# Key and value projections of a cross attention, moved into two earlier joins of a decoder kernel

### Which function is being tuned?

```python
q = split_heads(x @ Wq)                      # 16 heads of 64; x changes with every stage
k, v = split(context @ Wkv)                  # context: an input, [2048 tokens, 256]
k = concat(null_k, split_heads(k)); v = concat(null_v, split_heads(v))
out = softmax(q * 64**-0.5 @ k.T) @ v        # within a sequence
out = layernorm(out @ Wout) * ln_scale + ln_bias
```

### What was edited?

The context is loaded whole into SBUF once and stays there. The keys of cross1 for all quads (32 items of 128 x 512) are made in the join mj on TensorE, copied out by ScalarE and stored to DRAM; at the end of the first cross attention the stores are waited for. In the first block of the causal attention the first quad's keys are loaded back, into a buffer whose other halves GpSimd clears there, and each quad of cross1 loads the keys of the next one. The values of the first two quads are made in the join fj; those of the third and fourth inside cross1, one quad ahead. The first blocks of the attention stages go, their loads and small products move into other blocks, and the quads of the two cross attentions are written out instead of looped over. The core of the diff:

```diff
+class Keys:
+    NQ, NC = NB // QB, 8
+    def __init__(self, nc, ctx, weights, context):
+        self.weights, self.context = weights, context
+        self.dram = nc.dram_tensor("keys_dram", [self.NQ, self.NC, P, QT], F32)
+        self.stage = ctx.enter_context(nc.sbuf_tensor("keys_stage", [P, self.NQ * self.NC, QT], F32))
+        self.stored = ctx.enter_context(nc.semaphore("keys_stored"))
+        self.items = [(n, c) for n in range(self.NQ) for c in range(self.NC)]
+    def product(self, pe, bank, n, c):
+        wk = self.weights.tile[:, :].rearrange("p (k n) -> p k n", k=2)
+        for kc in range(2):
+            ins = pe.matmul(bank, wk[:, kc, c * P:(c + 1) * P], self.context.tile[:, kc, n * QT:(n + 1) * QT], start=(kc == 0), stop=(kc == 1))
+        return ins
+    def keep(self, act, bank, i):
+        return act.copy(self.stage[:, i, :], bank)
+    def store(self, sp, i):
+        n, c = self.items[i]
+        sp.dma_start(self.dram[n, c, :, :], self.stage[:, i, :]).then_inc(self.stored, 16)
+    def wait(self, eng):
+        eng.wait_ge(self.stored, 16 * len(self.items))
...
+class Values:
+    NQ = 2
+    def __init__(self, nc, ctx, weights, context, H, dh):
+        self.weights, self.context, self.H, self.dh = weights, context, H, dh
+        self.tile = ctx.enter_context(nc.sbuf_tensor("values", [P, self.NQ, QB, H, dh + 1], F32))
+        self.items = [(n, b, half) for n in range(self.NQ) for b in range(QB) for half in range(2)]
+    def product(self, pe, bank, n, b, half):
+        at = self.H * self.dh
+        wv = self.weights.W[:, at:3 * at].rearrange("p (k n) -> p k n", k=2)
+        tok = (n * QB + b) * T
+        for kc in range(2):
+            ins = pe.matmul(bank, self.context.tile[:, kc, tok:tok + T], wv[:, kc, half * BANK:(half + 1) * BANK], start=(kc == 0), stop=(kc == 1))
+        return ins
+    def keep(self, act, bank, n, b, half):
+        per = BANK // self.dh
+        return act.copy(self.tile[:, n % self.NQ, b, half * per:(half + 1) * per, 0:self.dh], bank.rearrange("p (h d) -> p h d", d=self.dh))
...
+class KeyHalves:
+    def __init__(self, nc, ctx, keys):
+        self.keys = keys
+        self.tile = ctx.enter_context(nc.sbuf_tensor("key_halves", [P, 16, QT], F32))
+        self.loaded = [ctx.enter_context(nc.semaphore(f"key_halves_in{n}")) for n in range(Keys.NQ)]
+        self.halves = self.tile[:, :, :].rearrange("p (c e) t -> p c e t", e=2)
+    def load(self, sp, n, c):
+        for e in range(2):
+            rows = slice(64 * e, 64 * e + 64)
+            sp.dma_start(self.tile[rows, 2 * c + e, :], self.keys.dram[n, c, rows, :]).then_inc(self.loaded[n], 16)
+    def start(self, sp):
+        for c in range(Keys.NC):
+            self.load(sp, 0, c)
+    def wait(self, eng, n=0):
+        eng.wait_ge(self.loaded[n], 32 * Keys.NC)
+    def clear(self, pool):
+        pool.memset(self.halves[64:128, :, 0, :], 0.0)
+        return pool.memset(self.halves[0:64, :, 1, :], 0.0)
...
-            def schedule(now, before):
+            def schedule(quad, now, before):
                 work = {h: [] for h in range(-1, H + 1)}
                 if now:
                     work[-1] += [("x", 0)]
                 if before:
                     work[-1] += [("y", 0)]
                 if now:
-                    work[-1] += [("k", 0), ("n", 0), ("q", 0)]
-                    work[0] = [("v", b, 0) for b in range(QB)]
+                    work[-1] += [("n", 0), ("q", 0)]
                     for c in range(1, NC):
-                        work[max(0, 2 * c - 3)] += [("k", c)]
                         work[2 * c - 2] += [("q", c)]
-                    for b in range(QB):
-                        work[2 * b + 1] += [("v", b, 1)]
+                    if Values.NQ <= quad + 1 < NB // QB:
+                        for b in range(QB):
+                            for half in range(2):
+                                work[2 * (2 * b + half) % H + (b >= 2)] += [("v", b, half)]
                     for c in range(NC):
...
-        extra = {"cross0": 1, "causal": 0, "cross1": 2}[kind]
-        ctx_loads = 32 if kind == "cross0" else 16
-        kz4 = a["kz"][:, :, :].rearrange("p (c e) t -> p c e t", e=2) if kind == "cross1" else None
-        def load_context(sp, quad):
-            sp.dma_start(ctq[:, :, :], d["ctx"][:, :, bass.ds(quad * QT, QT)]).then_inc(q["ctx_loaded"], 16)
-            if kind == "cross0":
-                sp.dma_start(mrow[:, :], d["mask_r"][bass.ds(quad * QT, QT)].partition_broadcast(P)).then_inc(q["ctx_loaded"], 16)
-        with nc.Block(no_gpsimd_drain=True) as block:
-            @block.sync
-            def _(sp):
-                if kind == "cross0":
-                    sp.dma_start(mcol[:, :], d["mask_t"]).then_inc(q["loaded"], 16)
-                if kind == "cross1":
-                    sp.dma_start(nk[:, :], d["nk"].partition_broadcast(P)).then_inc(q["loaded"], 16)
-                    sp.dma_start(nv[:, 0:dh], d["nv"].partition_broadcast(P)).then_inc(q["loaded"], 16)
-                if KC == 2:
-                    load_context(sp, 0)
-                    sp.wait_ge(q["ctx_loaded"], ctx_loads)
-                if extra:
-                    sp.wait_ge(q["loaded"], 16 * extra)
-                d["weights"].wait(sp)
-            @block.vector
-            def _(dve):
-                dve.memset(a["vo"][:, :, :, dh:dh + 1], 1.0).then_inc(q["init"], 1)
-                if kind == "cross1":
-                    dve.memset(nv[:, dh:dh + 1], 1.0).then_inc(q["init"], 1)
-                    dve.memset(kz4[64:128, :, 0, :], 0.0).then_inc(q["init"], 1)
-                    dve.wait_ge(q["loaded"], 32)
-                    d["weights"].wait(dve)
-                    by_head = lambda t: t.rearrange("p (h d) -> p h d", h=H)
-                    dve.tensor_tensor(by_head(qn[:, :]), by_head(wq), bc(nk[:, :].unsqueeze(1), [P, H, dh]), ALU.mult).then_inc(q["dve_step"], 1)
-                    dve.wait_ge(q["dve_step"], 1)
-                    dve.tensor_reduce(wqn[:, :], by_head(qn[:, :]), AX.X, ALU.add).then_inc(q["init"], 1)
-            @block.gpsimd
-            def _(pool):
-                if kind == "cross1":
-                    pool.memset(kz4[0:64, :, 1, :], 0.0).then_inc(q["init"], 1)
-        s.barrier()
         def run(quad, now, before, more=False):
             norms = (2 if kind == "cross1" else 1) if before else 0
             if kind == "cross1":
-                order, work, at = schedule(now, before)
+                order, work, at = schedule(quad, now, before)
+                a["vo"] = d["values"].tile[:, quad % Values.NQ, :, :, :] if now else None
                 null["at"] = lambda h: at[("n", 0)]
             with nc.Block(no_gpsimd_drain=True) as block:
                 ahead = [] if before else d["ahead"]
-                if KC == 2 and more or ahead:
+                stored = [] if now or kind != "cross0" else [d["stored"]]
+                if kind == "cross1" and more or ahead or stored:
...
+                        for w in stored:
+                            w.wait(sp)
                         for w in ahead:
...
+                        if kind == "cross1" and more:
+                            for c in range(NC):
+                                sp.wait_ge(q["scores_done"], 2 * c + 2)
+                                d["keys"].load(sp, quad + 1, c)
+                            d["keys"].wait(sp, quad + 1)
                         for w in ahead:
                             w.wait(sp)
-                        if not more:
-                            return
-                        if kind == "cross0":
-                            sp.wait_ge(q["d_used"], before + 3)
-                            sp.wait_ge(q["mneg_ready"], 1)
-                        else:
-                            sp.wait_ge(q["a_used"], max(n for w, n in at.items() if w[0] in "kv"))
-                        load_context(sp, quad + 1)
-                        sp.wait_ge(q["ctx_loaded"], ctx_loads)
...
+                                ins = d["values"].product(pe, bank, quad + 1, *w[1:])
...
+                        if kind == "causal" and not before:
+                            d["keys"].clear(pool).then_inc(q["zeroed"], 1)
...
+                        if kind == "causal" and not before and h == 4:
+                            d["null"].wait(dve)
+                            d["null"].project(dve, ch)
...
-        run(0, True, False, KC == 2)
-        if KC == 2:
-            with nc.Fori(1, NB // QB - 1) as quad:
-                run(quad, True, True, True)
-            run(NB // QB - 1, True, True)
+        last = NB // QB - 1
+        run(0, True, False, True)
+        if kind == "causal":
+            with nc.Fori(1, last + 1) as quad:
+                run(quad, True, True)
         else:
-            with nc.Fori(1, NB // QB) as quad:
-                run(quad, True, True)
-        run(NB // QB - 1, False, True)
-def join_phase(nc, k, tag, normf_dram=None):
```

(164 more changed lines are left out.)

35 lines of the change are left out of this document (10 added, 25 removed).

### Where does the old version spend its time?

One profiled execution on the slowest core, in us unless ns is written; L12 is line 12 of the kernel. 1 busy time (PEld: TensorE's weight loads), 2 busy tenths in 40 slices (PEclk: granted clock), 3 DMA queues, 4 the chain that ended last, 5 costly groups with the idle time before them and its releaser, 6 DMA issues. The chain is left out here.

```text
span 2603.4 us, 33090 instructions
## 1 busy us (share of the span) xinstructions
PE 2050.4 (79%) x10471; PEld 1307.6 (50%) x10471; DVE 1948.8 (75%) x3702; ACT 1373.7 (53%) x2435; POOL 1265.9 (49%) x1177
## 2 busy tenths in 40 slices
PE   3888888878888873885898898688979989956653
PEld 1333333333333331773566666478857667744442
DVE  3899999999999997655888886457645544657777
ACT  4777777767777761222555554234434434523655
POOL 2999999999999996004755552100011111110001
PEclk8999999999999997878999999889879999979996
DMA  3444444444344440101000000010000000000000
GB/s 118 147 144 141 144 159 147 141 153 147 137 152 148 145 157 26 34 12 44 1 1 2 5 10 1 0 52 1 0 9 9 3 6 8 1 1 1 1 1 17
DMA packets 44250, 157.94 MB, mean 61 GB/s; under 512 B 3520, under 2 KB 5312, under 8 KB 43840
## 3 DMA queue, kind: packets, MB, share of 16 engines
q1 hardware_dynamic: 44096, 156.07, 17.7%
HBM read 153.96 MB, written 2.10 MB: 60 GB/s over the span
## 5 line engine op out<-in xcount | busy, mean ns | idle before, releaser
L581 POOL TENSOR_TENSOR m_hc<-m_h,m_rows 128x512 f32<-128x512 f32 x512 | 650.1, 1290 | 36.8 <-DVE m_h L524 24.7
L635 PE MATMUL m_ps<-m_hc,ident 128*128 128x512 f32 x1024 | 541.8, 638 | 85.4 <-POOL m_hc L581 67.0
L524 DVE TENSOR_TENSOR_SCAN m_h<-m_dA,m_ps 128x512 f32<-128x512 f32 x336 | 397.7, 1200 | 37.8 <-PE m_ps L651 33.8
L635 PEld LDWEIGHTS m_ps<-m_hc,ident 128*128 128x128 f32 x1024 | 182.0, 199 | 338.3 <-POOL m_hc L581 215.5
L601 ACT ACTIVATE m_dA<-m_dt,m_A 128x508 f32<-128x508 f32 x336 | 235.8, 713 | 73.1 <-DVE m_h L524 71.2
L571 POOL TENSOR_TENSOR m_dBu<-m_dtu,m_rows 128x512 f32<-128x512 f32 x176 | 230.4, 1309 | 2.8 <-POOLq L79 2.8
L524 DVE TENSOR_TENSOR_SCAN m_h<-m_ps,m_dBu 128x512 f32<-128x512 f32 x176 | 213.3, 1212 | 0.5 <-POOL m_dBu L571 0.4
L512 DVE TENSOR_TENSOR m_ps<-m_ps,m_rows 128x512 f32<-128x512 f32 x256 | 178.4, 697 | 16.4 <-PEq L79 3.9
L1203 POOL TENSOR_TENSOR cross_nullpart<-cross_prob,cross_nv 128x260 f32<-128x260 f32 x64 | 40.3, 631 | 299.5 <-DVE cross_osb L835 164.2
L1942 PE MATMUL q_ps<-q_junk,q_bits 128*128 128x256 bf16 x837 | 112.7, 283 | 78.1 <-DVE q_junk L1982 77.3
L812 ACT ACTIVATE cross_prob<-cross_prob 128x516 f32<-128x516 f32 (+1 forms) x96 | 60.7, 632 | 186.4 <-DVE cross_prob L854 186.4
(11 more groups left out here) (351 smaller groups left out, 4824.3 us busy)
## 6 DMA issues: line engine op xcount, KB each, us to landing
m_rows<-m_rows_dram SPq DMA_DIRECT2D x128, 1024.0 KB, 5.2
cross_ctq<-in_ctx SPq DMA_DIRECT2D x8, 512.0 KB, 4.2
w_W<-in_c_w SPq DMA_DIRECT2D x1, 3072.0 KB, 9.6
m_taps<-in_mamba_taps SPq DMA_DIRECT2D x4, 512.0 KB, 7.5
m_Wp<-in_mamba_w SPq DMA_DIRECT2D x4, 443.0 KB, 6.7
f_Wq<-in_f_w SPq DMA_DIRECT2D x2, 768.0 KB, 7.4
f_Wr<-in_f_w SPq DMA_DIRECT2D x2, 580.0 KB, 5.3
X<-in_x SPq DMA_DIRECT2D x1, 1024.0 KB, 4.9
```

Of the source, the lines that this page charges most:

```text
L524: dve.tensor_tensor_scan(h[:, g % H_SLOTS, :], decay_of(g), term_of(g), 0.0, ALU.mult, ALU.add).then_inc(q["scan_done"], 1)
L581: pool.tensor_tensor(hc[:, g % 6, :], h[:, g % H_SLOTS, :], row_of(g, 1), ALU.mult).then_inc(q["hc_done"], 1)
L635: pe.matmul(ps[:, g % MC, :], ident[:, :], hc[:, g % 6, :], start=(i < MC), stop=(i >= NK - MC)).then_inc(q["acc_done"], 1)
```

### How long did it take before?

| | |
|---|---|
| time, median of 3 runs | 2606.21 us (2605.69 to 2607.69) |
| profiled execution: its own time, its span | 2605.17 us, 2603.4 us |
| TensorE matmul, weight load | 79%, 50% of the span |
| VectorE, ScalarE, GpSimd | 75%, 53%, 49% |
| mean granted TensorE clock | 0.912 of full speed |

### Faster or slower?

The kernel now needs 1.1% less time.

The changed kernel takes 2578.18 us (median of 4 runs, 2575.81 to 2583.34) against 2606.81 us, a ratio of 0.9893 with a 95% interval of 0.9880 to 0.9905: 28.6 us less. Its profiled execution took 2583.3 us (span 2580.4), 23.0 less than the profiled span before.

The account below looks back on a forecast made before the run. Prediction: cross1 is bound by TensorE (73.7 of 80 us busy in a typical stretch). 2606 - 74 (cross1) - 8 (set-up) + 28 + 17 (joins) + 3 (null-key product) = 2572 us, range 2552 to 2596.

Parts of the forecast that it names:

- Set-up, "8 us mostly goes": Between the causal attention and cross1: the set-up from 1911.6 to 1920.0 mostly disappears, saving 8 us.
- Savings in cross1, 74 us: In the last cross attention: all four quads lose key matmuls, the first and last also values, saving 74 us.
- The middle two give 14 us each, the outer two 23: Quads of cross1: middle two stay TensorE-bound, 14 us each; outer two near VectorE's work plus waits, 23 instead of 27.5.
- The joins, +28 and +17: Joins lengthen: behind the scan 33.7 to about 62 us with keys, behind the local layers 13 to about 30 with values.
- Null-key product, "+3 at most": In the causal attention: the null-key product moved there adds at most 3 us.
- Stores and reloads hide behind matmuls: Stores and reloads of the moved work should hide behind matmuls; no time was added for them.
- The way to the other side, keys at the lower clock (110 us): Key matmuls at TensorE's lower clock, freed quads bound by an engine chain: about 2661 us; slower given 0.08.

### Why was the prediction right, and where its terms were not?

The time, 2578.2 us, lies in the range of 2552 to 2596 and near the 2572 forecast. The main cause, though, is not the one that the forecast put first. Of the 28.6 us, 17.3 come without any matmul moved: with both projections back in their own quads, and only the rest of the change kept, the kernel took 2589.7 us instead of 2607.0. Moving keys and values brought some 11.5. The intervals are wide (0.9917 to 0.9952 of the time before for the one, 0.9880 to 0.9905 for both together), but they do not overlap. The traces add up to the same: with the projections moved the second cross attention (cross1) was 57.5 us shorter than in the kernel with neither moved, and the two joins 30.0 and 15.9 longer, 11.6 in all.

The forecast had 23 us for the moved matmuls (74 saved, less 34 and 17 for the lengthened joins, if its +28 for the first join is read with 6 us of removed set-up taken off) and 11 for the rest. The first was 11.5 too large; the second came out 6 larger, which the 5.9 us of the written-out loops, not in the forecast, would cover. That the sum ended 6 us off and not 12 is therefore luck in part.

- *Set-up, "8 us mostly goes".* Right. The gap between the causal attention and cross1 fell from 9 us to 1, and the block ahead of the first cross attention went too (the forecast can be read to have that inside the join's +28). With both blocks put back on the changed kernel it took 13.7 us more. Writing the looped quads out, which the forecast left out, is worth 5.9 us by itself (kernel before, 2601.4 us).
- *Savings in cross1, 74 us.* The mis-sized step. It went from 389.3 to 329.9 us, 59.4 (to 332.7 in the kernel with the set-up blocks put back). Counted from the kernel with neither projection moved, matmuls that run for 82.9 us in the joins (55.2 of keys, 27.7 of values) came out of cross1, and it got 57.5 us shorter. Of the missing 25 us, 17.0 are idle time of TensorE (36.5 to 53.5 us); the other 8.4 are busy time, which fell by only 74.5 (350.9 to 276.4) as the granted clock went down in every quad.
- *"The middle two give 14 us each, the outer two 23".* The third quad gave 10.9 and the second 12.4; the first, 14.8, which is more than half of what was missing from the 74. There VectorE, behind a GpSimd that was held by a sum across partitions, waited 6.6 us; with that sum replaced by a copy the quad took 64.2 us instead of 70.5, and would have given 21. With neither projection moved that wait was there too, 3.4 us, but TensorE had projections to go on with and lost 0.6 us to waits for probabilities; now it loses 9.7. The last quad gave 21.2.
- *The joins, +28 and +17.* Close: +23.7 behind the scan layers and +15.1 behind the local layers. The keys take 55.2 us at the full clock, one join hides 25 of them and the other 12 of the values' 27.7. Not forecast: the first cross attention, right behind the keys, took 158.1 to 158.8 us in four traces with keys in the join and 160.2 to 161.8 in four without.
- *Null-key product, "+3 at most".* Not far off, but it left out a cost beside it. The first quad of the causal attention, where the product and GpSimd's clearing of the key buffer were put, took 54.0 to 54.6 us in five traces, against 50.5 in both of the kernels with the old set-up and 48.4 with clearing and product in a block of their own. Of these 4 to 6 us, 3.1 are VectorE's first copy beside the clearing. The causal attention as a whole took 223.3 us instead of 216.4 in the profiled executions, but its later quads, with the same instructions, differ by up to 5 us from trace to trace.
- *"Stores and reloads hide behind matmuls".* The traces agree: the stores are issued as the items come out, and TensorE waited for no transfer in any quad of cross1. A kernel without them was not tried.
- *The way to the other side, keys at the lower clock (110 us).* Did not come: 128 matmuls took 55.2 us.

Each move was also tried alone. Below the kernel with neither moved, the keys gave 6.2 us (2583.6), the values 3.1 (2586.6) and both 11.5, so no hindrance between them is seen beyond the scatter of the runs (some 3 us either way), which is as large as the values' share. Per microsecond of matmuls taken out of cross1 both returned about 0.7 (38.2 of 55.2, 19.8 of 27.7). An expectation that the keys alone would reach 2572 us was wrong for the same reason as the 74: a quad that TensorE fills to over 90% still has waits that its spare work covers, and they come out as soon as that work goes.

### What carries over to other kernels?

Work taken out of a stage that one engine fills comes back at less than its length, here 0.7 of it, because that work also covered other engines' waits, and the granted clock was lower without it; look for these covered waits in the trace before (an engine that waits while the bottleneck stays busy: VectorE 3.0 us for GpSimd in the first quad before the change). A gap is worth filling only for what it hides: 41 us of joins (27.4 and 13.5) hid 37 of 83 us of matmuls. And when a large change gains, test the scaffolding by itself: here loads made earlier, blocks removed and loops written out brought 17 of the 28.6 us, and the move that they were made for the rest.

### What did the hardware show beyond expectation?

- A GpSimd sum across partitions of 0.4 us stood between two gaps, 5.86 us ahead of it and 6.82 behind it. The Trainium skill ("GPSIMD Engine Reference", Instruction dispatch) states that the first call to a freshly loaded kernel costs about 6 us with nothing to see in the profile. The gap ahead has that length, but no run shows that code was loaded in it. The gap behind, as long, is not on that page. With the sum replaced by a copy both are gone, and the longest wait of GpSimd's later products in that stretch is 3.62 us.
- VectorE's copy of 128x512 float32 from SBUF to SBUF took 3.51 us instead of 0.43, beside a GpSimd memset of 3.51 us that began 0.28 us earlier; it ended 0.28 us after the memset. In the kernel with the clearing elsewhere it took 0.43. The Trainium skill ("SBUF — State Buffer", Who interferes with whom) says that such a copy can need the port pair shared with GpSimd and is then blocked for the whole of the other's instruction; these rows agree.
- The same wait of 2.56 us on a busy TensorE was followed by a granted clock of 0.54 over 7.5 us in the third quad of cross1 and of 1.00 in the second. In the kernel with the sum replaced by a copy the second quad, with the same instructions and the same wait, got 0.58 there, and took 83.9 us instead of 80.5 (mean clock 0.92 and 0.96). So a small wait can cost more than its own length; what decides whether it does, these runs do not show.
